# The second layer's expert tiles move into one block with the first layer's sums and the attention

**Trace summary.** The page is one execution under the profiler, slowest core; times in us unless marked ns, Lnnn a source line. Parts: engine busy times, 40 slices in busy tenths (PEclk is TensorE's granted clock), DMA queues, the critical chain, the costliest instruction groups (busy, mean ns, idle before and its releaser), DMA issues. The chain is left out here.

```text
span 880.9 us, 16576 instructions
## 1 busy us (share of the span) xinstructions
PE 697.8 (79%) x4701; PEld 621.4 (71%) x4701; DVE 578.3 (66%) x2383; ACT 444.5 (50%) x1287; POOL 423.0 (48%) x568
## 2 busy tenths in 40 slices
PE   7998899998899999987799359898844989999400
PEld 7887788888888888877688348776633867777300
DVE  3676667787788778877677362535443867776268
ACT  3454444444444444456689212424222877878355
POOL 1033344566666566663355300554652455656683
PEclk9999999999999999998999655879856999999755
DMA  9990033332333333324664350010114223410072
GB/s 292 274 252 13 14 115 121 104 109 92 114 128 127 126 128 117 103 101 165 212 197 143 102 144 0 31 43 31 44 33 133 78 83 102 119 37 16 19 203 84
DMA packets 93818, 95.76 MB, mean 109 GB/s; under 512 B 13698, under 2 KB 84040, under 8 KB 89504
## 3 DMA queue, kind: packets, MB, share of 16 engines
q1 hardware_dynamic: 79424, 75.37, 27.9%
q0 software_dynamic: 9216, 16.66, 5.9%
q10 hardware_dynamic: 5088, 2.68, 1.1%
HBM read 31.76 MB, written 31.61 MB: 72 GB/s over the span
## 5 line engine op out<-in xcount | busy, mean ns | idle before, releaser
L638 POOL CAST g_all<-g_f 128x256 fp32r<-128x256 f32 x201 | 95.9, 481 | 149.2 <-ACT g_f L953 148.7
L1088 DVE TENSOR_TENSOR g_all<-g_f,g_all 128x256 fp32r<-128x256 f32 x288 | 120.8, 430 | 4.9 <-ACT g_all L956 2.4
L684 POOL DMA_INDIRECT moe_out<-wide,tag_to x80 | 83.2, 1040 | 59.1 <-DVE wide L1105 39.7
L307 POOL DMA_INDIRECT slot_rows<-wide,posi x64 | 64.1, 1002 | 76.0 <-DVE posi L1672 58.3
L1894 POOL DMA_INDIRECT result_rows<-yrow,dest x80 | 81.7, 1022 | 20.7 <-issue 18.8
L929 ACT ACTIVATE tr<-bank 128x32 f32<-128x32 f32 x128 | 25.3, 198 | 128.5 <-PE bank L730 124.2
L325 PE MATMUL bank<-g_all,w_all 128*128 128x256 f32 (+1 forms) x256 | 83.5, 326 | 0.9 <-DVE g_all L2118 0.7
L2014 ACT ACTIVATE g_f<-bank,b1c 128x512 f32<-128x512 f32 (+1 forms) x96 | 59.6, 621 | 44.8 <-PE bank L327 41.6
L326 PE MATMUL bank<-g_all,w_all 128*128 128x256 f32 (+1 forms) x256 | 80.2, 313 | 0.0
L327 PE MATMUL bank<-g_all,w_all 128*128 128x256 f32 (+1 forms) x256 | 80.0, 312 | 0.0
L2118 DVE TENSOR_TENSOR g_all<-g_f,g_all 128x512 fp32r<-128x512 f32 (+1 forms) x96 | 56.7, 604 | 33.2 <-ACT g_all L2015 16.0
(11 more groups left out here) (344 smaller groups left out, 2328.1 us busy)
## 6 DMA issues: line engine op xcount, KB each, us to landing
dw<-w_all SPq DMA_DIRECT2D x22, 1024.0 KB
g_all<-w_all SPq DMA_DIRECT2D x10, 1024.0 KB, 4.6
wide<-moe_rows SPq DMA_DIRECT2D x40, 130.0 KB
slot_rows<-hs SPq DMA_DIRECT2D x8, 645.0 KB
result_rows<-hs SPq DMA_DIRECT2D x8, 512.0 KB
raw<-in_L_ffn_fc_w SPq DMA_DIRECT2D x16, 256.0 KB, 3.4
x1T<-result_rows SPq DMA_DIRECT2D x16, 256.0 KB, 3.5
x1T<-slot_rows SPq DMA_DIRECT2D x8, 387.0 KB
```

The source lines that it names most:

```text
L307: gp.indirect_dma_start(out=slots, out_offset=bass.IndirectOffsetOnAxis(ap=posi[:, i:i + 1], axis=0), in_=hid_rows[:, i // TOPK, :], in_of ...
L638: gp.tensor_copy(ghi(u), gf(u)).then_inc(hi_ready, 1)
L684: gp.indirect_dma_start(out=moe_out, out_offset=bass.IndirectOffsetOnAxis(ap=tag_to[:, i:i + 1], axis=0), in_=yrow[j % YR][:, k * P:(k + 1 ...
L1088: dve.tensor_tensor(glo(u), gf(u), ghi(u), ALU.subtract).then_inc(lo_done, 1)
```

**Old kernel.**

| stretch, us from the start | what runs | PE busy, us | granted clock |
|---|---|---|---|
| 0 to about 490 | recurrence and first layer's tiles | about 450 | 0.91 to 1.00 |
| 490 to 500 | last results sent | 0.4 | 0.64 |
| 500 to 540 | results loaded, added and turned; attention's constants | 26.2 | 0.50 |
| 540 to 652 | attention in eight groups, choice, spreading | about 94 | 0.50 to 1.00 |
| 652 to 675 | last rows spread and loaded | about 2 | 0.50 |
| 675 to 824 | second layer's experts | about 136 | mostly 1.00 |
| 824 to 881 | last results sent, normalization | 0 | 0.50 |

**Task.**

```python
h = scan(x, cond)                      # 128 steps, GRU-like, over 32 sequences at once
# first layer: 2 shared experts for all tokens, 8 routed ones, top 2, gelu, hidden 512
x = x + shared(h).mean(0) + sum_k(p_k * expert_k(h))
# attention within a sequence: A = softmax(Q2 K2) - alpha * softmax(Q1 K1), V from [cond, x]
hid = A @ V
# second layer: 8 experts, top 2, silu, hidden 512, with a capacity C = 2 * int(1.25 * 512) = 1280
scores = softmax(hid @ wg);  gates, idx = top_k(scores, 2);  gates /= sum(gates)
counts = masks.sum(0);  offsets = concat([0, cumsum(counts)[:-1]])
loc = cumsum(masks, 0) - 1 + offsets   # all first choices of an expert come ahead of its second ones
gates = gates * (loc_sel < C)          # a choice beyond the capacity counts nothing
y = silu(disp @ fc1.T + b1) @ fc2 + b2
x = x + layernorm(hid + sum_k(gates_k * y_k)) * gamma + beta
```

**Patch.** The results of the first layer are no longer summed at the end of the first block; the input is kept in SBUF once, by sequence (`xb`), and read by step from DRAM into four small buffers for the recurrence. The second and third blocks become one, `phase_attend`, ordered by slots (`LATER`). A group of four sequences begins every 16 slots: its sums, its attention, its choices and its spreading are laid out over slots -2 to 30 from its base. The second layer's experts now use the first layer's way: every expert has a region of 4096 rows, rows go there by one running count for first and second choices together, and tiles of 256 rows are picked on the chip once they are surely full; one unit is begun in a slot. The tiles number 40 (25 picked ahead of the last count, and 15 behind it), so the matmuls still cover 10240 rows. The capacity is applied at the end, as a weight of zero. Picked tiles have their weights copied within SBUF into two buffers for each layer (`d1`, `d2`). The high part of the hidden layer is made by GpSimd, VectorE and ScalarE in turn, and the low part for two units at once. `fc1` is handed in with its axes exchanged, so it isn't turned on the chip. The softmax of the choice is replaced by a tanh of the difference of the two best scores. The six filler matmuls of a group (`keep_clock`) in the attention are gone.

```diff
+def later_jobs():
+    out, sure = [], 0
+    for g in range(NG):
+        while sure < TOPK * GT * (g + 1) // CH - (E - 1):
+            out.append(("d", sure, g))
+            sure += 1
+    for e in range(E):
+        if e:
+            out.append(("d", sure + e - 1, NG - 1))
+        out.append(("s", e, NG - 1))
+    return out
+GT = GRP * P
+TE = TOPK * E
+ME = GRP * TE
+VW = P + E
+JOBS2 = later_jobs()
+DYN2 = [j for j in range(NJ) if JOBS2[j][0] == "d"]
+BASE = [2 + 16 * g for g in range(NG)]
+TILES_AT, BEHIND2 = 36, 7
+XR2, YR2, DR, DB2 = 7, 3, 2, 4
+AT2 = dict(add=-2, mix=0, x1=1, high=2, turn=3, low=3, rows=4, q=5, k=6, q_out=7, k_out=8, v0=7, v1=8, v0_out=9, v1_out=10, s=10, most=11, exp=12, share=14,
+           a=15, a_out=16, l=17, h=18, chosen=18, tanh=19, masks=19, h_out=19, rows_out=20, count=20, gates=20, places=21, place=22, send=23, pick=23)
+LAST_AT, KEEP_AT = BASE[-1] + 23, BASE[-1] + 60
+HI2_DVE, HI2_POOL = 2, 1
+WEIGHTS_AT = {4 * e: e for e in range(2, E)}
+SPLIT2_AT = {3 + 2 * i: i for i in range(2 * E)}
+LOW2_AT = {4 + 2 * i: i for i in range(2 * E)}
...
+        self.second = {t + BEHIND2: u for t, u in self.first.items()}
+        self.second_slot = {u: t for t, u in self.second.items()}
+        self.turn, self.rows, self.w1, self.w2, self.sums, self.back, self.send = {}, {}, {}, {}, {}, {}, {}
+        for j in range(NJ):
+            first, last = self.first_slot[HB * j], self.second_slot[HB * j + HB - 1]
+            self.turn[first - 3] = j
+            self.rows[first - 7] = j
+            self.w1[first - 4] = j
+            self.w2[first + 2] = j
+            self.sums[last + 1] = j
+            self.back[last + 3] = j
+            self.send[last + 5] = j
...
-        slots = nc.dram_tensor("slot_rows", (SLOT_ROWS, ROWW), F32, kind="Internal").ap()
+        slots = nc.dram_tensor("slot_rows", (MOE_ROWS, RW), F32, kind="Internal").ap()
-        phase_attention(nc, d, locals())
-        phase_experts_norm(nc, d, locals(), out)
+        phase_attend(nc, d, locals(), out)
...
-                for g in range(NG):
-                    if g >= YG:
-                        sp.wait_ge(mix_acc, g - YG + 1)
-                    for q in range(TOPK):
-                        sp.dma_start(yg[g % YG][q].rearrange("p (b c) -> p b c", c=P), y_src[q, g]).then_inc(yg_in[g % YG], 16)
 
...
-                def add(g):
-                def finish(g):
-                for g in range(NG + 1):
-                    if g < NG:
-                        add(g)
-                    if g:
-                        finish(g - 1)
+def phase_attend(nc, d, m, out):
...
+                def load_y(g):
+                    if g:
+                        sp.wait_ge(mix_acc, g)
+                    for q in range(TOPK):
+                        sp.dma_start(v3(yg[q]), moe_src[q, g]).then_inc(yg_in, 16)
...
+                def tile_in(j):
+                    kind, i, g = JOBS2[j]
+                    if j == 0 or JOBS2[j - 1][2] != g:
+                        sp.wait_ge(sent_rows, 16 * TOPK * GRP * (g + 1))
+                    if j >= XR2:
+                        sp.wait_ge(y_sent[(j - XR2) % YR2], 16 * CT * ((j - XR2) // YR2 + 1))
+                    if kind == "s":
+                        if i == 0:
+                            sp.wait_ge(last_step, 4)
+                        row = sp.value_load(last_rows_u[0:1, i:i + 1], min_val=0, max_val=MOE_ROWS - CH)
+                    else:
+                        sp.wait_ge(pick_step, PICK_STEPS * (i + 1))
+                        row = sp.value_load(tile_er[0:1, 2 * i + 1:2 * i + 2], min_val=0, max_val=MOE_ROWS - CH)
+                    sp.dma_start(xr[j % XR2], slots[bass.ds(row, CH), :].rearrange("(n p) c -> p n c", p=P)).then_inc(rows_in[j % XR2], 16)
+                def first_weights(j):
+                    kind, t, g = JOBS2[j]
+                    if kind == "d":
+                        if t == 0:
+                            sp.wait_ge(w_lo_ready, 2 * E)
+                            sp.wait_ge(bias5_ready, 2)
+                        if t >= DR:
+                            sp.wait_ge(h1_done, HB * DYN2[t - DR] + HB)
+                        if t >= DB2:
+                            sp.wait_ge(yT_ready, DYN2[t - DB2] + 1)
+                        e = sp.value_load(tile_er[0:1, 2 * t:2 * t + 1], min_val=0, max_val=E - 1)
+                        sp.dma_start(d1[t % DR].bitcast(F32), w_all[:, bass.ds(e * SW + NSH * SW, 2 * H)].bitcast(F32)).then_inc(d1_in[t % DR], 16)
+                        sp.dma_start(db[t % DB2][:], bias5[:, bass.ds(e * (HB + 1), HB + 1)]).then_inc(db_in[t % DB2], 16)
+                def second_weights(j):
+                    kind, t, g = JOBS2[j]
+                    if kind == "d":
+                        if t >= DR:
+                            sp.wait_ge(l2_done, HB * DYN2[t - DR] + HB)
+                        e = sp.value_load(tile_er[0:1, 2 * t:2 * t + 1], min_val=0, max_val=E - 1)
+                        sp.dma_start(d2[t % DR].bitcast(F32), w_all[:, bass.ds(e * SW + NSH * SW + 2 * H, 2 * H)].bitcast(F32)).then_inc(d2_in[t % DR], 16)
...
+                def high_part(u):
+                    p = u // 2
+                    gp.wait_ge(silu_done, SILU_DONE[u])
+                    atleast(gp, l2_done, 2 * (p - 4) + 2)
+                    gp.tensor_copy(ghi(u), gf(u)).then_inc(hi_pool, 1)
+                def dispatch(g, o):
+                    if o == 0:
+                        gp.wait_ge(hrow_ready, g + 1)
+                        gp.wait_ge(pos_ready, g + 1)
+                        if g == 0:
+                            gp.wait_ge(hrow_zero, 1)
+                    i = g * GRP * TOPK + o
+                    gp.indirect_dma_start(out=slots, out_offset=bass.IndirectOffsetOnAxis(ap=pos_all[:, i:i + 1], axis=0),
+                                          in_=hrow[:, o // TOPK, o % TOPK, :], in_offset=None,
+                                          bounds_check=last_slot, oob_is_err=False).then_inc(sent_rows, 16)
+                def send(j, k):
+                    if k == 0:
+                        gp.wait_ge(yrow_ready, j + 1)
+                    if j < SURE:
+                        to = xr[j % XR2][:, k, P:P + 1].bitcast(U32)
+                    else:
+                        if k == 0:
+                            gp.wait_ge(tags_ready, j - SURE + 1)
+                        to = tag_to[:, (j - SURE) * CT + k:(j - SURE) * CT + k + 1]
+                    gp.indirect_dma_start(out=results, out_offset=bass.IndirectOffsetOnAxis(ap=to, axis=0),
+                                          in_=yrow[j % YR2][:, k * P:(k + 1) * P], in_offset=None,
+                                          bounds_check=last_result, oob_is_err=False).then_inc(y_sent[j % YR2], 16)
...
+                def first_layer(u):
+                    j, hb = LATER.units[u]
+                    turn = LATER.w1_turn[("u", u)]
+                    if hb == 0:
+                        kind, i, g = JOBS2[j]
+                        pe.wait_ge(cols_ready, 2 * j + 2)
+                        if kind == "d":
+                            pe.wait_ge(d1_in[i % DR], 16 * (i // DR + 1))
+                    w1_free(turn)
+                    w_h, w_l = weights_of(u, 1)
+                    mm3(pe, w1_bank(turn), w_h, w_l, xs_hi[j % 2], xs_lo[j % 2], True, True).then_inc(h1_done, 1)
+                def second_layer(u):
+                    j, hb = LATER.units[u]
+                    if hb == 0:
+                        kind, i, g = JOBS2[j]
+                        if j >= 2:
+                            pe.wait_ge(yrow_ready, j - 1)
+                        if kind == "d":
+                            pe.wait_ge(d2_in[i % DR], 16 * (i // DR + 1))
+                    pe.wait_ge(lo_done, u // 2 + 1)
+                    w_h, w_l = weights_of(u, 2)
+                    mm3(pe, y_bank(j, 0), w_h, w_l, ghi(u), glo(u), hb == 0, hb == HB - 1).then_inc(l2_done, 1)
...
+                def mix(g):
+                    pe.wait_ge(added, g + 1)
+                    bank_free(pe, "mix", g)
+                    for j in range(GRP):
+                        t = pe.transpose(bank_a[:, seq(j)], yg[0][:, seq(j)], ident[:])
+                    t.then_inc(mix_acc, 1)
...
+                for s in range(LATER.n):
+                    if s in LATER.turn:
+                        turn_rows(LATER.turn[s])
+                    if s in LATER.first:
+                        first_layer(LATER.first[s])
+                    if s in LATER.second:
+                        second_layer(LATER.second[s])
+                    if s in LATER.back:
+                        turn_back(LATER.back[s])
+                    if s == BASE[0] + AT2["v0"]:
+                        turn_alpha()
+                    for g in LATER.at(s, "count"):
+                        count(g)
+                    for g in LATER.at(s, "h"):
+                        states(g)
+                    for g in LATER.at(s, "l"):
```

(130 more changed lines are left out.)

1275 lines of the change are left out of this document (575 added, 700 removed).

**Outcome.** Change in run time: +3.2%.

The kernel after is slower: 910.4 us in the median of 10 runs (903.2 to 931.43) against 888.32 us (874.14 to 901.8, 10 runs) for the kernel before, ratio 1.032 with a 95% interval of 1.0263 to 1.0378. The forecast was 853 us, reckoned from 899.04 us for the kernel before, so a ratio of 0.949. The profiled execution took 899.14 us with a span of 897.3 us (before: 882.66 and 880.9).

The account below looks back on a forecast made before the run. Behind 500 us, partly loaded PE was to gain by overlap alone: 501 us, then 62, 140, 84, 4 and 42 give 833, with late tiles 841, or 858 by the span's ratio; 853 us was taken, range 822 to 888.

Parts of the forecast that it names:

- the last 19 tiles: End of the experts: the 76 last units and the drain were forecast to take 84 us.
- sending and normalization: End of the kernel: the last write was forecast at 4 us and the normalization at 42.
- 62 + 140 = 202 us: Group slots: 62 us until slot 70 with only one tile, then 140 for slots 70 to 150, five groups and 20 tiles.
- a group alone takes 14 us: Until slot 70, with only one tile there: 4.4 groups run by latency at some 14 us each, 62 us.
- with 16 units about 28: Slots 70 to 150: 8.4 us and 16 units of 0.95 make 23.6; waits between four engines bring that to some 28.
- the forecast's price for a unit: Experts: 147 matmuls in 20 us, about 7 for each unit, give 0.95 us; an expert of the third block about 0.93.
- The fillers: Attention: of a group's 11.1 us of busy PE, 2.7 are fillers, now gone, which leaves 8.4.
- The rival that was named: Weight copies stall each of 32 picked tiles by 2 us or more, attention's links stretch shared slots: some 920 us; slower, chance 0.08.
- the 140 us of the forecast: Slots 70 to 150, with five groups and 20 tiles, at some 28 us for a group.

**Why the prediction was wrong.**

The forecast had the right place and the wrong sign, 853 us against 910.4. It said that the experts' matmuls stay the same (160 units; a unit is one 128-wide part of the hidden layer for a tile of 256 rows, four to a tile), and that the first layer's sums, the attention's waits and the drain (the last rows spread and loaded, with PE idle) would be filled with tiles. The end came out near it: the last 19 tiles took 89.9 us with their drain (84 forecast), and sending and normalization 51.3 (46). The miss lies ahead of that. For the groups, with most of the first 21 tiles among them, the forecast had 62 + 140 = 202 us, and the profile has 85.8 + 167.5 = 253.3.

**The step that failed: a group alone takes 14 us, and with 16 units about 28.** The main cause is the first of the two prices. A group alone took 22.3 us in the kernel after. With the tiles taken out of the slots of the last four groups and nothing else changed, these four and their drain took 86.3 us. So the groups cost 85.8 + 86.3 = 172.1 us, where 14 us for each makes 132 over the same slots (4.4 and 5 groups): 40 of the 51 us that were missed. The tiles added 167.5 - 86.3 = 81.2 us, where 28 less 14 for each of five groups makes 70: the other 11.

The forecast of 28 us is hardly below the plain sum of its own prices, 14 and 16 times 0.95, so it counted on little overlap there. Its gain was in the 14 us, which are the old attention's alone: the kernel before spends 169.4 us on sums and constants (41.0), attention (108.0) and drain (20.4), and with 132 for all of it the sums and the drain were nearly put at nothing. They came back in the groups. This also gives the loss against the kernel before: groups 172.1 us against 169.4, tiles 81.2 + 89.9 = 171.1 against 154.2, the end 51.3 against 55.3, together the 15.6 us between the two profiles.

**The overlap of tiles and groups saved nothing at the forecast's price for a unit.** By the count of matmuls the 81.2 us are the work of 73 units, 1.11 us each, and a unit of the old kernel costs 0.93 to 0.95. With the slots empty PE waited 14.7 us for the softmax there; with tiles that wait is gone, but PE stood idle for 36.5 us of the stretch in place of 20.6. One limit to this: with no tile begun before the last group, the 21 picked tiles behind each other took 113 us, 1.35 for a unit, and against that the shared slots save some 30 us in the profile. But that profile is of an execution of 939.41 us, where four took 918.76 to 947.19, and the timed ratios, 1.031 and 1.032, show no difference.

**Why a group takes 22 us and not 14.** In the old attention a group takes 13.6 us because its softmax runs while PE makes the next group's queries, keys and values. In the new order nothing of the kind stands there. That the order does this was shown in the kernel before: with only the fillers left out, a group took 12.9 us; with the fillers out and the new order, 17.0 us, and the kernel 24.6 us more by the medians. The other 5 us go with the sums, which now stand at the head of every group's chain, and with the clock, 0.50 in two intervals; this part is argued and not tested. With many fillers one interval took 18.9 us at full clock, but the four groups together were no shorter (85.7 us).

**The fillers** (matmuls without a use, there to keep the clock up). The forecast took them as 2.7 us of a group that simply fall away. In the kernel before, taking them out is worth 95.4 - 90.0 = 5.4 us over seven intervals, 0.8 for a group, and the kernel ran at 0.983 of its time. In the new kernel, 12 fillers put back in each group raised the clock from 0.58 to 0.69 in the groups alone and left their time at 85.1 us (85.8 without them); with tiles they took 3.8 us off 167.5. The ratio was 1.019 (1.008 to 1.031) against 1.032 (1.026 to 1.038). So dropping them is not what made a group take 22 us; a per cent of the kernel's time on their account is not excluded.

**The rival that was named.** The forecast's way to slower was weight copies that stall each picked tile (one whose expert is found on the chip, so that its weights are copied into a buffer) by 2 us or more, together with attention's links that stretch the shared slots: 920 us. The outcome came near that number but, as far as the profile shows, not by the copies: with them left out the stretch with tiles took 168.6 us, no less, and only the tail fell, from 89.9 to 82.4 us. The times allow them more (ratio 1.011, 0.996 to 1.026, against 1.032). The stretched slots in the same sentence did happen, though groups without any tile were slow too, which it didn't name. It deserved more than a chance of 0.08: no row showed two such chains sharing four in-order engines without loss.

**What stays open** is which link holds the shared slots at some 33 us for a group. Neither the clock (163.7 us at 0.86 against 167.5 at 0.79), nor the switches between activation tables (172.3 us without them), nor copies (168.6), nor GpSimd's conversions (171.2), nor closer groups (184.5, longer) gave the 140 us of the forecast. PE waits there for 36.5 of 167.5 us, spread over rows that arrive from DRAM (9.5 us), high and low parts of the hidden layer, and waits without a named releaser (8.8 us). That many small waits in a fixed order add up is argued from this and not tested; giving the tiles of a group more slots behind its spreading, which could take the 9.5 us away, was not tried.

**What to carry to other kernels.**

Before pricing an overlap at "work of the busiest engine", find in the old order which work of the next item covers each wait of the present one, and check that the new order still has it there: a chain in slots of its own has lost it. Work that moves into such a chain, as the sums did here, has a price of its own too. Price a shared stretch by the sum of both until a run shows less, take both prices from the new form, and test it by running one of the two alone in the same slots. Fillers for the clock are worth a trial without them: in the kernel before they cost more than they gave (0.983 of its time without them).

**What the runs showed of the hardware.**

The switch of the activation table is one instruction of 1.28 us in this trace, and eleven of them run between 570 and 715 us. With the nine of the stretch with tiles gone, the stretch took 172.3 us against 167.5: they cost nothing that this run could tell. The Trainium skill ("ScalarE: Activation LUTs", "What ACT_TABLE_LOAD costs") gives about 1283 ns for the load and about 1380 ns of drain for each switch; the trace agrees on the first, and shows no second: the activation ahead of the load ended at 710.05 us, the load began at 710.06 and took 1.28, and the exponential began at 711.35.

Picked tiles have 1 MB of weights each copied within SBUF. In the run without early tiles 21 of them in a row took 5.4 us each at 220 GB/s, where the 19 tiles behind them, eight of which use weights in place, took 4.6 each (88.3 us at 194 GB/s). That the copies bind there is likely and not shown: that run has no partner without copies, and in the kernel after leaving them out shortened the last 19 tiles, 11 of them picked, by 7.5 us. The clock at which a stretch runs is not read off its busy share: PE was busy for 17.1 of 22.3 us at 0.50 in one order of the attention, and for 13.2 of 17.2 us at 0.70 in another.
